# Retention with a running state, plain queries for the state product, and head-masked queries for the tail scores

### What is the reference?

```python
h = h + _L1_attn_ref(_layernorm(h, axis=-1), L1_attn_Wq, L1_attn_Wk, L1_attn_Wv, ...)

# in _L1_attn_ref: 16 heads of 16 channels
Q = jnp.einsum('bld,hde->bhle', x, Wq)
K = jnp.einsum('bld,hde->bhle', x, Wk)
V = jnp.einsum('bld,hde->bhle', x, Wv)
Dm = _decay_mask(Lq)          # gamma_h ** (l - m) where l >= m, else 0
scores = jnp.einsum('bhle,bhme->bhlm', Q, K) * Dm[None] / math.sqrt(HEAD_DIM)
out = jnp.einsum('bhlm,bhme->bhle', scores, V)
# then a norm by head, and the product with Wout
```

### What does the change do?

The state of the second chunk is now accumulated over both chunks in PSUM, so that the third chunk needs one state instead of two. GpSimd adds the two half-empty copies of the queries into one plain copy `rq_all`, which meets the state in one product instead of two. GpSimd also multiplies the last 17 queries by a mask for each head (`rq_tail`), and the tail's scores are made by two products over all 128 channels, instead of eight over 32 channels with drains between them. TensorE waits for these tiles before the first chunk's output.

```diff
+            rq_all = sb2("rq_all", [P, 2, SP])
+            rq_tail = sb2("rq_tail", [P, 2, NH // 2, CH[2][1]])
+            rq_summed, tails_done = sem2("rq_summed"), sem2("tails_done")
...
+                def sum_queries(i, b):
+                    read(pool, "rq1", i)
+                    nc.gpsimd.tensor_tensor(rq_all[:, :, :], rq[:, :, 0, :], rq[:, :, 1, :], ALU.add).then_inc(rq_summed, 1)
+                    pool.wait_ge(rq_summed, b + 1)
+                    r = CH[2][1]
+                    nc.gpsimd.tensor_tensor(rq_tail[:, :, :, :], rq_all[:, :, None, QM:S].to_broadcast([P, 2, NH // 2, r]),
+                                            blockdiag[:, None, 0:P:16, None].to_broadcast([P, 2, NH // 2, r]), ALU.mult).then_inc(tails_done, 1)
...
                         attention_lo(i, 2)
                         mask(i, 4)
                         attention_lo(i, 3)
+                    if R:
+                        sum_queries(i, b)
                     if F:
                         pool.wait_ge(xn_done[2], 3 * a + 3)
...
                 def rs_tail(i):
                     t, r = CH[2]
-                    for n, pr in enumerate([pr + 4 * m for pr in range(4) for m in range(2)]):
-                        m, q = pr // 4, 32 * (pr % 4)
-                        if n in (2, 4, 6):
-                            pe.drain()
-                        last = mm(Y[BANK["rs8"]][0:r, 2 * r * n:2 * r * (n + 1)].rearrange("p (e q) -> p e q", e=2),
-                                  rk[q:q + 32, m, t:t + r], rq[q:q + 32, m, :, t:t + r], start=True, stop=True)
+                    for m in range(2):
+                        last = mm(Y[BANK["rs8"]][0:r, 0:NH * r].rearrange("p (r m q) -> p m r q", m=2, q=2 * r)[:, m], rk[:, m, t:t + r],
+                                  rq_tail[:, m].rearrange("p h q -> p (h q)"), start=True, stop=True)
                     filled(last, "rs8")
...
-                def retained(i, c):
+                def retained(i, b, c):
...
                     if c == 0:
                         read(pe, "state", i)
+                        pe.wait_ge(tails_done, b + 1)
...
-                        for cc in range(c):
-                            for e in range(2):
-                                mm(bank[:, o:o + r], state[:, 2 * cc + m, :], rq[:, m, e, t:t + r],
-                                   start=(cc == 0 and e == 0), stop=False, skip_group_check=True)
+                        if c:
+                            mm(bank[:, o:o + r], state[:, 2 * c - 2 + m, :], rq_all[:, m, t:t + r], start=True, stop=False, skip_group_check=True)
...
                         for c in range(2):
                             for m in range(2):
                                 n = 2 * c + m
-                                last = mm(Y[BANK["state"]][:, n * P:(n + 1) * P], rkt[:, c, m * P:(m + 1) * P], heads_of(c, m), start=True, stop=True)
+                                for cc in range(c + 1):
+                                    last = mm(Y[BANK["state"]][:, n * P:(n + 1) * P], rkt[:, cc, m * P:(m + 1) * P], heads_of(cc, m),
+                                              start=(cc == 0), stop=(cc == c))
```

More of the change, by code:

```diff
@@ L1160, in turn @@
                     if R:
-                        retained(i, 0)
+                        retained(i, b, 0)
                     if E:
@@ L1187, in turn @@
                         free("rs8", i)
-                        retained(i, 1)
+                        retained(i, b, 1)
                         rs_tail(i)
@@ L1195, in turn @@
                     if R:
-                        retained(i, 2)
+                        retained(i, b, 2)
                     if F:
```

### What did one profiled run look like?

How to read it: one execution, slowest core, us unless ns; L and a number is a source line. 1 busy time by engine, 2 the same in 40 slices (tenths; PEclk the granted TensorE clock), 3 DMA queues, 4 the chain that set the end, 5 groups by cost and what they waited for, 6 DMA issues and landing times. The chain is left out here.

```text
span 3328.9 us, 70662 instructions
## 1 busy us (share of the span) xinstructions
PE 3132.3 (94%) x26227; PEld 2471.5 (74%) x26227; DVE 1998.5 (60%) x4273; ACT 1238.7 (37%) x2404; POOL 850.3 (26%) x1126
## 2 busy tenths in 40 slices
PE   7778999999999999999999999999999986999999
PEld 7756777777777777777777777777777764777777
DVE  4344655555655555555565555566655543888888
ACT  3224544444444444444444444444444420000000
POOL 2223322223333232322333222332322210001000
PEclk9988999999999999999999999999999986999999
DMA  8520000000000000000000000000000001111110
GB/s 273 175 68 8 11 15 18 20 14 13 13 13 13 13 13 13 13 13 13 17 13 13 13 20 17 13 13 13 13 13 11 11 11 69 35 35 36 36 35 31
DMA packets 76732, 100.42 MB, mean 30 GB/s; under 512 B 8632, under 2 KB 63264, under 8 KB 76416
## 3 DMA queue, kind: packets, MB, share of 16 engines
q1 hardware_dynamic: 52720, 73.19, 6.8%
q10 hardware_dynamic: 21552, 20.12, 1.8%
q0 software_dynamic: 2400, 6.26, 0.6%
HBM read 62.08 MB, written 28.51 MB: 27 GB/s over the span
## 5 line engine op out<-in xcount | busy, mean ns | idle before, releaser
L736 DVE RECIPROCAL den<-banks 128x256 f32<-128x256 f32 (+1 forms) x288 | 482.9, 1677 | 346.6 <-PE banks L994 257.8
L491 POOL TENSOR_TENSOR probs<-probs,tri 128x512 f32<-128x512 f32 x256 | 327.7, 1280 | 1118.0 <-ACT probs L574 1118.0
L572 ACT ACTIVATE probs<-banks 128x768 f32<-128x768 f32 x256 | 207.2, 809 | 903.2 <-PE banks L967 903.2
L500 POOL TENSOR_TENSOR ot_lo<-ot_f,ot_hi 128x256 fp32r<-128x256 f32 x256 | 175.2, 684 | 506.7 <-ACT ot_hi L581 506.6
L1365 DVE SCALAR_TENSOR_TENSOR acc<-banks,hot,acc 128x256 f32<-128x256 f32 (+1 forms) x483 | 233.5, 483 | 37.4 <-PE banks L1444 19.0
L766 DVE TENSOR_TENSOR rs_sb<-banks,tri 128x512 f32<-128x512 f32 x256 | 164.7, 685 | 144.1 <-PE banks L1010 143.9
L994 PE MATMUL banks<-probs,v 128*64 128x256 f32 (+1 forms) x2048 | 231.9, 349 | 12.0 <-POOL probs L491 12.0
L967 PE MATMUL banks<-qt,kt 64*128 64x256 f32 (+1 forms) x2048 | 239.3, 352 | 0.0
L1061 PE MATMUL banks<-wo_hi,ot_hi 128*128 128x256 f32 (+1 forms) x768 | 219.5, 286 | 0.0
L574 ACT ACTIVATE probs<-probs 128x768 f32<-128x768 f32 x256 | 216.7, 846 | 6.9
L994 PE MATMUL banks<-probs,ones 128*64 128x256 f32 (+1 forms) x2048 | 218.6, 336 | 0.0
(11 more groups left out here) (255 smaller groups left out, 7353.7 us busy)
## 6 DMA issues: line engine op xcount, KB each, us to landing
patch<-patches SPq DMA_DIRECT2D x49, 384.0 KB, 4.0
eh<-h_ret SPq DMA_DIRECT2D x68, 128.0 KB, 2.0
out_rows<-acc ACTq DMA_DIRECT2D x68, 128.0 KB, 1.7
h_out<-h SPq DMA_DIRECT2D x32, 256.0 KB
h_ret<-h_out SPq DMA_DIRECT2D x32, 256.0 KB
h_img<-emb ACTq DMA_DIRECT2D x49, 128.0 KB, 3.2
ewT<-w_ewT SPq DMA_DIRECT2D x8, 512.0 KB, 4.0
h_in<-h_img SPq DMA_DIRECT2D x32, 128.0 KB
```

The lines of the kernel that those rows point to most:

```text
L491: nc.gpsimd.tensor_tensor(diag, diag, tri[:, None, None, :].to_broadcast([P, 2, 2, P]), ALU.mult).then_inc(prob_done, 1)
L500: nc.gpsimd.tensor_tensor(ot[1][:, u, 0:QM], ot_f[:, k % 2, :], ot[0][:, u, 0:QM].bitcast(F32), ALU.subtract)\
L572: nc.scalar.activation(probs[:, u % 2, :, :], banks[:, 0:2, 0:SW], ACT.Tanh, scale=HD ** -0.5 / CAP).then_inc(cap_done, 1)
L736: nc.vector.reciprocal(den[:, k % 2, 0:w], OD_BANK[k % 2][:, w:2 * w]).then_inc(inv_done, 1)
```

### How long did it take before?

| | before |
|---|---|
| time, median of 3 runs | 3325.32 us (3322.07 to 3326.68) |
| the profiled execution's own time | 3330.99 us |
| its span in the profile | 3328.9 us |
| TensorE busy (PE) | 3132.3 us, 94% |
| TensorE weight loads (PEld, overlap PE) | 2471.5 us, 74% |
| VectorE (DVE) | 1998.5 us, 60% |
| ScalarE (ACT) | 1238.7 us, 37% |
| GpSimd (POOL) | 850.3 us, 26% |
| from 1000 to 2000 us: PE, DVE, ACT, POOL busy | 968.29, 587.90, 455.51, 296.77 us |
| granted TensorE clock there | 0.98 of full |

### Did it help?

Change in run time: -3.3%.

The changed kernel takes 3215.91 us (median of 4 runs, 3214.10 to 3218.32) against 3324.43 us before. The ratio is 0.9674, with a 95% interval of 0.9657 to 0.9691.

The account below looks back on a forecast made before the run. TensorE was taken to bound the second stage's turns: 0.64, 1.35 and 0.66 us saved against 0.55 us added, net 2.1 us a turn, 67 us in 32 turns, for 3260 us, range 3240 to 3288.

Parts of the forecast that it names:

- TensorE bounds the turn, and work taken from it counts one for one: Second stage: TensorE is busy 968 of 1000 us and issues in order, so removed work shortens the turn almost one for one.
- The few tenths that were feared to return as waits: Second-stage turn: a few tenths may return as waits for ScalarE's and VectorE's results, since the turn gets shorter around them.
- The terms of the sum: TensorE's work per turn: 0.64, 1.35 and 0.66 us saved, 0.55 us added, net 2.1 us.
- The second chunk's state products: TensorE, second chunk: 4 records for each half of the channels are halved, saving 0.32 us twice, 0.64 us a turn.
- The third chunk: TensorE, third chunk: 8 state-product records for each half of the channels fall to a quarter, saving 1.35 us a turn.
- The tail: TensorE, tail scores: 16 records with three drains, 1.34 us, become 4 records of some 0.68 us, saving 0.66 us.
- The longer state product: TensorE, state product: 8 records become 12, adding half of 1.16 us at most, put at 0.55 us a turn.
- GpSimd's new work fits ahead of the attention mask: GpSimd, ahead of the mask: sum and product take about 2.1 us; 2.7 us of room, so the delay just fits.
- The slow way: GpSimd's new operations at half rate, 4.1 us: masks slip, TensorE waits 2.5 us a turn, 3340 us; chance of slower 0.03.
- a granted clock of 0.98: TensorE from 1000 to 2000 us: clock noted beside 968 us busy; no term for a change in it.

### Why was the prediction right on the work and wrong on the size?

The prediction was that TensorE bounds the turn, that 2.1 us a turn of its work go, and that 67 us follow, for 3260 us. The time fell by 108.5 us, to 3215.91 us. **The main cause of the gain is the work taken from TensorE, 2.24 us in each of 32 turns, 72 us. The main cause of the part that was missing in the forecast is the granted TensorE clock:** before, the clock fell to half for 3.41 us in most turns (a half-clock stretch, below); of 24 such stretches in 28 turns the change left 2, at about 1.5 us each 34 us.

**TensorE bounds the turn, and work taken from it counts one for one: right.** A turn with no half-clock stretch went from 77.20 to 74.96 us, and TensorE stays 97% busy from 1000 to 2000 us. With only the new tail it was 76.31 us, with only the new state products 75.85 us, and 0.89 + 1.35 us are the whole 2.24 us. The few tenths that were feared to return as waits did not: from 1000 to 2000 us TensorE waited for ScalarE's GELU 13.6 us before and after, and for VectorE's `h` 0.8 us a turn in both.

**The terms of the sum: right in total, with errors that nearly cancel.** The second chunk's state products were taken to halve with their records, 0.64 us saved. The timeline after has 0.42 us where 0.64 us stood, twice, so 0.44 us were saved: two records do not cost half of four. The third chunk, the last 17 tokens of a sequence, was put at 1.35 us and gave it, 2.38 to 1.03 us. The tail was put at 0.66 us and gave 0.89 us: its two masked products take 0.56 us from start to start, not 0.68, and they begin 0.11 us sooner behind the second chunk's last row. The longer state product was put at 0.55 us and took 0.44 us more. The net is 2.24 us against 2.1 us; in 32 turns, 72 us against 67. With the clock as before, that would have been about 3252 us, inside the range: the work was forecast well, and it is not what took the time out of it.

**GpSimd's new work fits ahead of the attention mask: right.** GpSimd's two new operations, the sum of the query copies and the product with the head mask, took 1.87 us where 2.1 us were foreseen. The attention mask behind them ended at 1499.67 us and its product began at 1500.57 us. The slow way, in which GpSimd runs at half the rate and the time is 3340 us, did not occur.

**The step that failed is the clock.** The prediction noted a granted clock of 0.98 and took it for a constant. It gave the clock no term of its own, so it put at nothing what the change does to it. But 0.98 is a mean of 1.00 and of stretches at half of it, and a mean over 1000 us hides that most of them stood behind the very products that the change removes. Before, TensorE ran the third chunk until 1577.37 us, and the window from 1577.30 to 1580.70 us had a clock of 0.54; the feed-forward product in it took 2.87 us, after the change 1.67 us. A turn with such a stretch lasts 78.74 us, without one 77.20 us. 17 of 28 turns had it at this place, about 72 us into the turn, and after the change none has. 7 turns had it about 56 us into the turn, after the change 2.

**What brings the stretches behind the third chunk was tested.** Before, eight state products of 17 columns ran for the third chunk, after the change two. With the old state products and the new tail, 24 turns of 28 have a stretch behind the third chunk, at 3300.58 us. With the new state products and the old tail with its drains, none has, at 3262.30 us. With the changed kernel and only the third chunk's eight products of 17 columns put back (each pair run twice over on the same state) 19 turns have one, at 3284.47 us; with ten dense products ahead of the third chunk in their stead, and the turn within 0.1 us as long, none has, at 3276.73 us. So the thin products of the third chunk bring them. The profile shows no idle time there: TensorE is busy for all 3.30 us ahead of the fall, the last 2.3 us in the thin products of the third chunk. Which property of these products counts, their 17 columns or another in which they differ from the dense ones (those run in one record each, these in two), no run tells apart.

The Trainium skill, in "TensorE: Matmul & The Clock Gate", section "HAM oscillation — how this bites in real kernels", puts such falls down to gaps in which TensorE is idle, in its case while it waits for transfers. This trace agrees in part for the stretches near 56 us: idle time stands ahead of them, 0.88 of 3.30 us, but the longest gap in it is 0.67 us, a wait for GELU. For those behind the third chunk it does not agree, since the profile shows no gap at all; here the measurement decides.

**Part of the clock's gain depends on the turn's length or layout, and that part isn't explained.** The waits for GELU near 56 us are the same in all kernels (13.6 or 13.7 us in 26 waits from 1000 to 2000 us), and yet the number of turns with a stretch there differs: 2 in the changed kernel (turn 74.96 us), 12 with the old tail (75.85 us), 16 with ten dense products added (76.24 us), and 13 with the turn filled to 77.20 us by dense products far away. In that last kernel a turn was also seen with 0.89 us of idle time in 3.40 us at this place and a full clock behind it, so this idle time does not bring the fall each time.

So the 34 us can't be split for certain. The filled kernel has the turn length of the one before and 13 stretches against its 24: by this pair 11 stretches, 17 us, belong to the thin products, and the other 11 went as the turn got shorter. By the pair with 76.3 us, thin against dense products, it is only 20 against 16, 6 us, since stretches that leave one place come back at the other. The length alone doesn't decide either: with the tail alone changed, the turn is 76.31 us and 31 stretches stand in 28 turns, with thin products put back in the third chunk alone it is 76.30 us and there are 20. The place at which a stretch begins creeps from turn to turn (before: 72.8, 72.5, 72.3 us, then a turn without one), so length and layout together may decide how often it meets a place that brings it on. That is argued from the lists of turns and not shown.

**Taking dense work out elsewhere saved nothing.** With 19 dense products a turn left out of the kernel before, TensorE waited 2.0 us a turn for VectorE's second norm, a further half-clock stretch followed that wait in 26 turns of 28, and the kernel took 3375.90 us, against 3326.16 us for the kernel before in the same session.

### What carries over to other kernels?

Where TensorE bounds the kernel and its mean granted clock is a little below 1, look for the stretches at half clock in short windows before summing durations: two lengths of the same turn (here 78.74 and 77.20 us) are the sign. The mean clock alone does not show them. Ask what stands ahead of each one. In this kernel a run of products of 17 columns, or short waits of 0.9 us together, cost their own time and in many turns 1.5 us more behind them; the whole change was worth half again the work that it removed. A change of the turn's length or layout moves how often the stretches occur, by 14 of 28 turns here, so that changes of about 1% are not additive in a kernel like this: the tail alone gave 25.6 us and the state products alone 63.9 us, and both together 108.5 us.

### What did the runs show that was not expected?

- The clock fell to half with TensorE shown busy in 3.30 of 3.30 us, behind eight products of 17 columns (in two records each) with the small score products between them.
- Less work made the kernel slower: 19 dense products fewer a turn, 3375.90 against 3326.16 us in the same session.
- Dense products added to the changed kernel cost more than their own time: 1.28 us a turn, 41 us in 32 turns, took 61 us (3276.73 against 3215.91 us), with 14 more half-clock stretches.
- GpSimd's sum of 548 elements took 1.15 us, less than its 1.29 us for 512 elements with a broadcast operand.
